# Freeing PSUM slots at their last read, turning the maxima of later groups one piece later, and loading the second maxima by ScalarE's queue

## The chip, the cores and the metric

One Trainium2 chip, 8 cores. Each core runs the same program on its own part: cores 2b and 2b + 1 share sequence b of four, and each of the two makes the outputs of every other block of 128 tokens. No data goes between cores. The metric is the time of one execution on the device in microseconds (us), as the slowest core shows it.

## The reference, cut to what matters

Input x is 4 sequences x 1024 tokens x 128 features, in float32. Four layers follow, each with a residual sum:

```
x = x + time_and_channel_mix(norm(x))     # recurrent mix, then a gated MLP
x = x + experts(norm(x))                  # 8 experts, the best 2 of a token
x = x + attention(x)                      # 16 heads of 8 features
x = x + experts(norm(x))
```

The attention is where the change lies:

```
xn = norm(x) * gamma + beta
q, k, v = xn @ Wq.T + bq, xn @ Wk.T + bk, xn @ Wv.T + bv      # 16 heads x 8
attn = q @ k.T / sqrt(8) + rel            # rel: interpolated position bias
attn = where(later key, -inf, attn)
out = softmax(attn) @ v @ Wo.T + bo
```

## The kernel before

Each core computes the first layers for all 1024 tokens of its sequence, and the attention's queries and the last layer for its own 512. The program is one file of instruction streams, one for each engine, and each engine runs its own stream in order. They are held together by semaphores: `e.wait_ge(s, n)` stands in an engine's queue until `s` has reached `n`.

**The attention stage** (about 135 to 227 us of the profile) is cut into 8 *groups*, numbered `u` from 0 to 7: two halves of the own queries (256 each) times four groups `g` of four heads. Queries of the first half see the keys of the first 512 tokens, those of the second half all 1024. Since a softmax needs a maximum for each row first, each group passes twice over its products of queries and keys:

- *Pieces*: TensorE multiplies queries by keys into a PSUM bank of 128 x 512 (line 1287), and VectorE reduces each row to its maximum (line 1369 where the causal mask is added on the way, line 1372 elsewhere). A group has 6 pieces in the first half and 14 in the second.
- *Parts of the maxima*: VectorE splits the negated maxima into two bf16 numbers in small steps (1423, 1427, then 1429, the "second step").
- *The turn* ("max"): TensorE transposes those (1293) into a PSUM bank, ScalarE copies them to SBUF (1439), and a transfer of 4 KB puts them into the rows 110 and 111 of the queries (1245, `QL` for the lower keys, and a second one to `QU` for the upper keys in the second half). So the next product subtracts the maximum by itself.
- *Scores*: TensorE multiplies keys by queries again with those rows (1317, and a mask by 1321), two banks to a *unit*. ScalarE takes the exponential (1452). There are 3 units to a group in the first half, 7 in the second. Four steps later TensorE multiplies by the values (1334), ScalarE copies the result out (1468), TensorE turns it (1345), and VectorE divides by the sum (1398, 1401).

The second half's part of the input needs its own norm ("centre" 269, "variance" 284, the norm's steps 311 to 318), its keys (product 1142, ScalarE's bf16 copy 1146, VectorE's three steps 1152, 1155 and 1157 that split the rest) and its queries (1162, ScalarE 1168 and 1169, VectorE 1174, 1176, 1178). They are woven into the pieces of groups 0 to 2. Their three bf16 parts are laid out by transfers: keys by SyncE (1213, six of 128 KB), lower queries by GpSimd and upper queries by SyncE (1224, six of 64 KB each). The first piece of the second half waits for all of them.

**The order** is made by a short planner: a list `events`, in which `make_pieces` lays pieces down and hangs the other steps on the number of the piece (table `entry`, and `turn_at` for the turn of a group's maxima). TensorE, VectorE and ScalarE all walk that list, each taking its own part of every event.

**The ring.** Everything that goes through PSUM banks 5, 4 and 0 in turn (pieces, turns of maxima, keys, queries, the bias, turned outputs) has a running number. TensorE writes to number n once the user of that bank before it, number n - 3, is free. What says so is this function before the change, and in it only the maxima have a signal of their own; all others count on `free`, which VectorE raises in its order:

```python
def slot_free(no):
    kind, u, _, _ = ringed[no]
    return {"max": (A["mxt"], u + 1)}.get(kind, (A["free"], freed[no]))
```

For keys and queries VectorE raises `free` by an instruction of its own behind its three steps.

SyncE's queue in this stage reads, in order: the maxima of group 0, the second half's keys, the maxima of group 1, the upper queries, and the maxima of groups 2 to 7.

Of the kernel before, what the change touches and what calls it, by code (L numbers as in the profile page):

```python
# [100 lines left out]
def build(nc, x, w, out):  # L101
    with ExitStack() as ctx:
# [8 lines left out]
        bank = [pair[i // 2][:, i % 2, :] for i in range(8)]  # L111
# [855 lines left out]
        def cut_work(n, dt=F32):  # L967
# [35 lines left out]
        last_unit = [max(n for n, (v, _, _) in enumerate(UNITS) if v == u) for u in range(len(GROUPS))]  # L1003
        entry = {3: [("centre", 1)], 5: [("variance", 1)], 8: [("norm", 1)], 9: [("values", 0)], 11: [("keys", 1)],
                 13: [("queries", 1)], 14: [("values", 1)], 17: [("bias", 0)]}
        events, made, late_maxima = [], [0], []

        def make_pieces(upto):

            while made[0] < min(upto, len(pieces)):  # L1010
                n = made[0]
                events.extend((kind, 0, arg) for kind, arg in entry.get(n, ()))
                events.append(("piece", *pieces[n]))
                made[0] += 1
                final = made[0] == len(pieces)
                for u, at in enumerate(last_piece):
                    for i in range(PARTS):
                        if n == at + 1 + i // 2 or final and at + 1 + i // 2 > n:
                            events.append(("part", u, i))
                    turn_at = at + 2 + MAX_LATER  # L1020
                    if n == turn_at:
                        events.append(("max", u, 0))
                    elif final and turn_at > n:
                        late_maxima.append(u)
# [33 lines left out]
        for ev in events:  # L1058
# [8 lines left out]
            ("pe", ("pv", "turn_out", "turn_att", "proj")), ("dve", ("turn_out", "turn_att", "proj")), ("act", ("copy_out",)))}  # L1067
        by_act = ('max',)
        ringed = [ev for ev in numbered if ev[0] in RINGED]
        freed = list(itertools.accumulate(kind not in by_act for kind, *_ in ringed))  # L1070

        def slot_free(no):

            kind, u, _, _ = ringed[no]
            return {"max": (A["mxt"], u + 1)}.get(kind, (A["free"], freed[no]))
        pack_no = {}
# [163 lines left out]

        def sp_maxima(e, u):
            half, g = GROUPS[u]
# [114 lines left out]
        def dve_attention(e, items):  # L1357
            for kind, u, arg, no in items:
                half, g = GROUPS[u]
                if kind in RINGED and kind not in by_act:  # L1360
                    bk = bank[bank_of[no]]
                    e.wait_ge(A["ready"], no + 1)
# [15 lines left out]
                elif kind == "keys":  # L1378
                    dve_keys(e, arg, bk)
                    e.sem_inc(A["free"], 1)  # L1380
                elif kind == "queries":
                    dve_queries(e, arg)
                    e.sem_inc(A["free"], 1)
                elif kind == "bias":
# [48 lines left out]
        def act_attention(e, items):  # L1433
            for kind, u, arg, no in items:
                if kind == "max":
                    if u >= 2:
                        e.wait_ge(nm_ld[u - 2], 16 * (1 + GROUPS[u - 2][0]))
                    e.wait_ge(A["ready"], no + 1)
                    e.activation(MXT[u % 2][0:NMAX, :], bank[bank_of[no]].bitcast(BF16)[0:NMAX, 0:HQ], ACT.Copy)\
                        .then_inc(A["mxt"], 1)  # L1440
                elif kind == "keys":
                    act_keys(e, arg, bank[bank_of[no]], (A["ready"], no + 1))
# [65 lines left out]
        def _(e):  # L1508
# [16 lines left out]
            sp_upper_bias(e)  # L1525
            sp_maxima(e, 0)
            sp_keys(e, 1)
            sp_maxima(e, 1)
            sp_upper_queries(e)
            for u in range(2, len(GROUPS)):  # L1530
                sp_maxima(e, u)
            for c in range(NOWN // TC):
# [112 lines left out]
        def _(e):  # L1645
            tm.dve_prepare(e)
            for stage, c in woven(
# [12 lines left out]
                stage(e, c)  # L1660
            dve_attention(e, numbered[1:body])
            for stage, c in woven(
# [129 lines left out]
```

## Time and profile before

| | us |
|---|---|
| median of 3 runs | 263.31 |
| the three runs | 262.67, 263.31, 273.46 |
| the profiled execution | 263.46 |
| its span on the slowest core (5) | 261.4 |
| spans of the other cores | 258.4 to 260.7 |
| TensorE busy on core 5 | 225.9 (86%) |
| VectorE busy | 197.0 (75%) |
| ScalarE busy | 168.4 (64%) |
| GpSimd busy | 59.2 (23%) |

Time is counted from the first instruction of the core's span. The 2 us between span and execution are start and end. A busy share is a mean over stages with different limits; what a wait costs is to be read at its place in the chain.

### The profile page before, as it was taken

Reading aid. Unit: us, or ns where it says so; the run is one execution under the profiler, and the core shown is the slowest. Engines: PE = TensorE matmul, PEld = TensorE weight load, DVE = VectorE, ACT = ScalarE, POOL = GpSimd, SP = SyncE. Lnnn points to the kernel's source line nnn. Section 1 sums busy time; section 2 is a strip of 40 time slices with the busy share of each in tenths; the row PEclk is TensorE's granted clock in tenths of the full one; section 3 lists DMA queues with packets and bytes.
Section 4 is the critical chain, followed back from the end, with each engine's and each line's share of the span. In section 5 each row is a group of like instructions: output and inputs, shape, how many; then the busy total and the mean of one; then the engine's idle time right before and its main releaser. Section 6 shows DMA issues by size and latency. Waiting matters only on the chain.

```text
span 261.4 us, 4355 instructions; the slowest of 8 cores (258.4 to 261.4 us)
## 1 busy us (share of the span) xinstructions
PE 225.9 (86%) x1478; PEld 156.0 (60%) x1478; DVE 197.0 (75%) x490; ACT 168.4 (64%) x298; POOL 59.2 (23%) x70
## 2 busy tenths in 40 slices
PE   2799678789699999999778576999899989999895
PEld 1466355658586776767544244555354556778894
DVE  0675899863864989898897898898887734378985
ACT  3677938596476785598641445555565689687683
POOL 1013174652322001699500063000000001001000
PEclk9997958799799999999999999999999999999999
DMA  5980000000000008811451054000000000000001
GB/s 111 318 278 0 1 1 3 0 0 0 0 3 0 1 0 94 229 45 43 132 135 51 14 143 100 3 0 5 4 0 3 2 5 0 4 0 3 0 0 43
DMA packets 8938, 11.59 MB, mean 44 GB/s; under 512 B 932, under 2 KB 7108, under 8 KB 8660
## 3 DMA queue, kind: packets, MB, share of 16 engines
q1 hardware_dynamic: 8172, 10.65, 15.6%
q0 software_dynamic: 336, 0.46, 0.8%
q8 instruction: 12, 0.20, 0.3%
q10 hardware_dynamic: 408, 0.20, 0.3%
q14 instruction: 10, 0.08, 0.1%
HBM read 6.77 MB, written 0.26 MB: 27 GB/s over the span
## 4 chain that ended last, share of the span: by engine, by line
PE 54%; DVE 20%; ACT 11%; issue 8%; DMA 6%; SPq 0%; DVEq 0%; ACTq 0%
PE pair L1334 7%; PE pair L1317 6%; PE pair L1287 5%; DVE work L838 4%; PE pair L408 3%; PE pair L808 3%; PE pair L615 3%; PE pair L809 3%; PE pair L810 3%; DVE gated_lo L856 2%; PE pair L879 2%; DMA QL<-work 2%; DVE work L1369 2%; PE pair L880 2%; PE pair L886 2%
## 5 line engine op out<-in xcount | busy, mean ns | idle before, releaser
L1452 ACT ACTIVATE under_gated<-pair 128x1024 f32<-128x1024 f32 x40 | 40.3, 1023 | 19.7 <-PE pair L1317 19.5
L828 ACT ACTIVATE work<-pair,c_f 128x512 f32<-128x512 f32 (+1 forms) x64 | 33.3, 576 | 11.3 <-DVE work L838 7.3
L1369 DVE CUSTOM_DVE_ANT_0 work<-pair,c_at 128x512 bf16<-128x512 f32 (+1 forms) x64 | 32.6, 553 | 7.0 <-PE pair L1287 6.2
L838 DVE TENSOR_TENSOR work<-work,pair 128x1024 f32<-128x1024 f32 (+1 forms) x32 | 30.5, 952 | 5.1 <-PE pair L819 3.2
L808 PE MATMUL pair<-h_hi,w_hi 128*128 128x512 f32 (+1 forms) x64 | 24.1, 377 | 1.0 <-ACT work L828 1.0
L1287 PE MATMUL pair<-KK,QL 110*128 110x512 bf16 (+1 forms) x64 | 20.0, 356 | 4.0 <-DVE work L1369 2.8
L845 ACT ACTIVATE gated_hi<-work 128x1024 fp32r<-128x1024 f32 x16 | 16.9, 1059 | 9.7 <-PE pair L886 5.5
L1317 PE MATMUL pair<-QL,KK 112*128 112x256 bf16 (+1 forms) x128 | 22.0, 260 | 0.9 <-DMA QL<-work 0.9
L1334 PE MATMUL pair<-under_gated,VS 128*32 128x256 f32 (+1 forms) x384 | 22.3, 350 | 0.1
L809 PE MATMUL pair<-h_lo,w_hi 128*128 128x512 f32 (+1 forms) x64 | 21.6, 337 | 0.0
L810 PE MATMUL pair<-h_hi,w_lo 128*128 128x512 f32 (+1 forms) x64 | 21.6, 337 | 0.0
L1372 DVE TENSOR_REDUCE work<-pair 128x1 f32<-128x512 f32 x32 | 20.4, 683 | 1.4 <-PE pair L1287 1.4
L856 DVE TENSOR_TENSOR gated_lo<-work,gated_hi 128x1024 fp32r<-128x1024 f32 x16 | 21.3, 1338 | 0.1
L688 POOL TENSOR_TENSOR h_lo<-H,h_hi 128x256 fp32r<-128x256 f32 x2 | 1.9, 943 | 78.8 <-ACT h_hi L684 78.8
L408 PE MATMUL pair<-H,KK 128*128 128x256 f32 x48 | 17.1, 529 | 0.0
L408 PEld LDWEIGHTS pair<-H,KK 128*128 128x128 f32 x48 | 13.2, 280 | 4.4 <-issue 1.0
L808 PEld LDWEIGHTS pair<-h_hi,w_hi 128*128 128x128 f32 x64 | 12.1, 189 | 4.6 <-ACT work L828 1.5
L879 PE MATMUL pair<-gated_hi,w_hi 128*128 128x512 f32 x32 | 14.2, 443 | 0.7 <-ACT gated_hi L845 0.6
L1317 PEld LDWEIGHTS pair<-QL,KK 112*128 112x128 bf16 x128 | 11.5, 98 | 5.0 <-DMA QL<-work 1.1
L1334 PEld LDWEIGHTS pair<-under_gated,VS 128*32 128x32 f32 x384 | 9.8, 109 | 7.3 <-issue 3.2
L1321 PE MATMUL pair<-c_bits 128*128 128x128 bf16 x64 | 13.2, 219 | 0.0
L1287 PEld LDWEIGHTS pair<-KK,QL 110*128 110x128 bf16 x64 | 5.9, 98 | 11.9 <-DVE work L1369 6.0
(209 smaller groups left out, 532.9 us busy)
## 6 DMA issues: line engine op xcount, KB each, us to landing
QL<-in_W SPq DMA_DIRECT2D x2, 1024.0 KB, 10.1
KK<-in_key_rows SPq DMA_DIRECT2D x1, 2048.0 KB, 17.0
KK<-under_h SPq DMA_DIRECT2D x12, 128.0 KB
QL<-under_own_gated SPq DMA_DIRECT2D x12, 80.0 KB
c_at<-in_at SPq DMA_DIRECT2D x1, 641.0 KB, 13.2
c_cm<-in_cm SPq DMA_DIRECT2D x1, 640.0 KB, 9.6
X<-in_x SPq DMA_DIRECT2D x4, 128.0 KB, 4.3
QU<-under_own_gated SPq DMA_DIRECT2D x12, 40.0 KB
```

What stands on the lines that cost most here:

```text
L408: last = e.matmul(ps, self.WM[:, m, half, :], src, start=(half == 0), stop=(half == 1), skip_group_check=True)
L808: e.matmul(ps[:, k, :], w1_hi[:, ex, ks], h_hi[:, at], start=True, stop=False)
L809: e.matmul(ps[:, k, :], w1_hi[:, ex, ks], h_lo[:, at], start=False, stop=False)
L810: m = e.matmul(ps[:, k, :], w1_lo[:, ex, ks], h_hi[:, at], start=False, stop=True)
L828: ins = e.activation(self.room.r[s % 2][:, k, :], self.z_ps[s % 2][:, k, :], ACT.Relu, bias=at_col["b1"][:, ex * HB + k:ex * HB + k + 1])
L838: e.tensor_tensor(self.room.gated[s % 2], self.room.r[s % 2], self.g_ps.unsqueeze(1).to_broadcast([P, HB, self.width]), ALU.mult).then_inc ...
L856: e.tensor_tensor(self.room.lo[:, s % NHG], self.room.gated[s % 2], self.room.hi[:, s % NHG].bitcast(F32), ALU.subtract).then_inc(made, 1)
L1287: m = e.matmul(bk[:, c0:c0 + n], query_columns(half, g, j, k0 >= CH, slot * P, P)[0:MAX0], KK[0:MAX0, g, j, k0:k0 + n], start=True, stop=T ...
L1317: m = e.matmul(ps[:, c0:c0 + n], KK[0:ROWS, g, j, kb * P:(kb + 1) * P], query_columns(half, g, j, kb >= 4, q0, n)[0:ROWS], start=True, sto ...
L1334: m = e.matmul(PVB[32 * j:32 * j + 32, q0:q0 + n], VS[:, g, v0:v0 + 32], PR[unit_no[u, arg, i] % NPR][:, b, c0:c0 + n], start=(kb == 0), s ...
L1369: ins = e.tensor_tensor_reduce(dump[no % 2][i][:, 0:n], bk[:, c0:c0 + n], at_col["mask"][:, CH - n:], 1.0, 1e8 * NEG, ALU.add, ALU.max, dst)
L1452: e.activation(PR[n % NPR], s_ps[n % 2][:, :, :], ACT.Exp).then_inc(A["exps"], 1)
```

## The change

Five edits, all in the attention stage:

1. The "centre" and "variance" steps of the second half's norm hang on pieces 4 and 6 in place of 3 and 5.
2. The slots of the second half's keys and queries no longer count on `free`. The keys' slot is free after VectorE's first step (`k_split` at 4), the queries' slot after ScalarE's copies (`q_f32` at 2): from there on nobody reads PSUM.
3. VectorE takes its steps on keys, and those on queries, one piece later than the list has them. The other engines keep the list's order.
4. The turn of the maxima of groups 2 to 6 stands one piece later in the list (`turn_at`). With it their place in the ring moves by one.
5. The 4 KB transfer of group 1's maxima is issued by ScalarE right behind its copy, and no longer by SyncE, where the upper queries now follow the keys.

```diff
-        entry = {3: [("centre", 1)], 5: [("variance", 1)], 8: [("norm", 1)], ...
+        entry = {4: [("centre", 1)], 6: [("variance", 1)], 8: [("norm", 1)], ...
...
-                    turn_at = at + 2 + MAX_LATER
+                    turn_at = at + 2 + MAX_LATER + (u >= 2)
...
-        by_act = ('max',)
+        by_others = ('max', 'keys', 'queries')
         ringed = [ev for ev in numbered if ev[0] in RINGED]
-        freed = list(itertools.accumulate(kind not in by_act for kind, *_ in ringed))
+        freed = list(itertools.accumulate(kind not in by_others for kind, *_ in ringed))
+
+        by_vector = list(numbered[1:body])
+        for kind in ("keys", "queries"):
+            at = next(i for i, ev in enumerate(by_vector) if ev[0] == kind)
+            ev = by_vector.pop(at)
+            after = next(i for i in range(at, len(by_vector)) if by_vector[i][0] == "piece")
+            by_vector.insert(after + 1, ev)
...
-            return {"max": (A["mxt"], u + 1)}.get(kind, (A["free"], freed[no]))
+            return {"max": (A["mxt"], u + 1), "keys": (A["k_split"], 4), "queries": (A["q_f32"], 2)}.get(kind, (A["free"], freed[no]))
...
                 elif kind == "keys":
-                    dve_keys(e, arg, bk)
-                    e.sem_inc(A["free"], 1)
+                    dve_keys(e, arg, bank[bank_of[no]])
                 elif kind == "queries":
                     dve_queries(e, arg)
-                    e.sem_inc(A["free"], 1)
...
                     e.activation(MXT[u % 2][0:NMAX, :], bank[bank_of[no]].bitcast(BF16)[0:NMAX, 0:HQ], ACT.Copy)\
                         .then_inc(A["mxt"], 1)
+                    if u == 1:
+                        copy_maxima(e, u)
...
-            sp_maxima(e, 0)
+            copy_maxima(e, 0)
             sp_keys(e, 1)
-            sp_maxima(e, 1)
             sp_upper_queries(e)
             for u in range(2, len(GROUPS)):
-                sp_maxima(e, u)
+                copy_maxima(e, u)
...
-            dve_attention(e, numbered[1:body])
+            dve_attention(e, by_vector)
```

`copy_maxima` is `sp_maxima` under another name. Below, line numbers of the changed kernel are some 7 higher in this stage.

VectorE around the second half's keys and queries, before. `ISA` is the masked maximum of a piece (L1369) and what reads its result; L1152 to L1157 are the keys' steps, L1174 to L1178 those of the queries, L1429 the second step on group 1's maxima.

```order
228 L1152 SCALAR_TENSOR_TENSOR XP<-pair,c_first,under_h 128x512 [waits at_k_split,at_k_hi,at_ready]
229 L1155 CAST under_h<-XP 128x512 [waits at_k_split]
230 L1157 TENSOR_TENSOR under_h<-XP,under_h 128x512 [waits at_k_split]
231 L1369 ISA work<-pair,c_at 128x256 [waits at_free,at_ready]
...
235 L1369 ISA work<-pair,c_at 128x512 [waits at_free,at_ready]
...
238 L1174 TENSOR_TENSOR XP<-XP,c_cm 128x256 [waits at_q_f32,at_ready]
239 L1176 CAST c_cm<-XP 128x256 [waits at_q_split]
240 L1178 TENSOR_TENSOR c_cm<-XP,c_cm 128x256 [waits at_q_split]
241 L1369 ISA work<-pair,c_at 128x512 [waits at_free,at_ready]
242 L1369 ISA work 128x1
243 L1429 SCALAR_TENSOR_TENSOR work<-work 128x2x4 [waits at_n3c]
```

The same place of VectorE now (L1159 to L1164 the keys, L1181 to L1185 the queries, L1434 the second step):

```order
228 L1376 ISA work<-pair,c_at 128x256 [waits at_free,at_ready]
...
232 L1159 SCALAR_TENSOR_TENSOR XP<-pair,c_first,under_h 128x512 [waits at_k_split,at_k_hi]
233 L1162 CAST under_h<-XP 128x512 [waits at_k_split]
234 L1164 TENSOR_TENSOR under_h<-XP,under_h 128x512 [waits at_k_split]
235 L1376 ISA work<-pair,c_at 128x512 [waits at_free,at_ready]
...
238 L1376 ISA work<-pair,c_at 128x512 [waits at_free,at_ready]
...
240 L1181 TENSOR_TENSOR XP<-XP,c_cm 128x256 [waits at_q_f32]
241 L1183 CAST c_cm<-XP 128x256 [waits at_q_split]
242 L1185 TENSOR_TENSOR c_cm<-XP,c_cm 128x256 [waits at_q_split]
243 L1434 SCALAR_TENSOR_TENSOR work<-work 128x2x4 [waits at_n3c]
```

A piece of group 1 (two of 256 columns) went ahead of the keys' steps, and one of group 2 ahead of the queries'.

TensorE around the turn of group 5's maxima, before. L1293 is that turn, L1317 scores, L1334 the product with the values of group 4, L1345 the turn of group 3's output, L1287 pieces.

```order
454 L1287 MATMUL pair<-KK,QL 128x512 x2
455 L1317 MATMUL pair<-QL,KK 128x256 x2
456 L1287 MATMUL pair<-KK,QL 128x512
457 L1293 MATMUL pair<-c_bits,work 8x128 x2
458 L1317 MATMUL pair<-QL,KK 128x256 x2
459 L1334 MATMUL pair<-under_gated,VS 32x256 x8
460 L1345 MATMUL pair<-c_cm,X 128x128 x2
461 L1287 MATMUL pair<-KK,QL 128x512
```

The same place now (each line number is 7 higher):

```order
454 L1294 MATMUL pair<-KK,QL 128x512 x2
455 L1324 MATMUL pair<-QL,KK 128x256 x2
456 L1294 MATMUL pair<-KK,QL 128x512
457 L1324 MATMUL pair<-QL,KK 128x256 x2
458 L1341 MATMUL pair<-under_gated,VS 32x256 x8
459 L1352 MATMUL pair<-c_cm,X 128x128 x2
460 L1294 MATMUL pair<-KK,QL 128x512
461 L1300 MATMUL pair<-c_bits,work 8x128 x2
```

The turn went behind half a unit of scores, the product with the values, the turned output and a piece.

## Rows read from the trace of the kernel before

**Rows 1.** Spans: core, us, mean granted clock of TensorE, the slowest core.

```profile
core 5: 261.4 us, clock 0.967
```

**Rows 2.** Busy us of each engine by stretch, core 5, with clock, DMA share, GB/s.

```profile
150.00:155.00 5.00, 3.13 (x21) 2.07 (x21) 4.86 (x19) 1.74 (x7) 2.48 (x5) 1.00 0.49 141
155.00:160.00 5.00, 3.61 (x33) 2.16 (x30) 4.78 (x20) 3.33 (x4) 4.17 (x6) 1.00 0.61 124
160.00:165.00 5.00, 4.02 (x51) 2.44 (x52) 3.62 (x16) 2.04 (x3) 0.00 (x0) 1.00 0.23 55
165.00:182.00 17.00, 16.72 (x182) 9.45 (x180) 15.15 (x44) 10.10 (x14) 0.00 (x0) 1.00 0.01 2
182.00:188.00 6.00, 4.98 (x53) 2.27 (x52) 5.46 (x20) 3.27 (x5) 0.00 (x0) 1.00 0.01 1
```

**Rows 3.** The chain that ended last, core 5: start, us, what.

```profile
149.30 0.76 DVE XP L1152
...
150.64 0.71 PE pair L1162 x2
...
154.88 0.38 ACT work L1439
...
155.28 5.49 DMA QL<-work
...
160.82 0.28 PE pair L1317
```

**Rows 4.** SyncE's queue in order of time, core 5: start, us, line, what.

```profile
149.23 3.94 SPq L1213 DMA_DIRECT2D KK<-under_h  x6
...
156.00 3.91 SPq L1224 DMA_DIRECT2D QU<-c_cm  x6
```

**Rows 5.** Core 3: a step of its chain, and TensorE's product behind it.

```profile
158.78 3.41 DMA QU<-c_cm
...
162.44 0.38 PE L1287 MATMUL pair<-KK,QL 110*128 110x512 bf16 x1 [0.40 <-DMA QU<-c_cm]
```

**Rows 6.** TensorE in order of time, core 5; in brackets idle before, its releaser.

```profile
150.64 0.70 PE L1162 MATMUL pair<-H,c_at 128*128 128x256 f32 x2 [1.61 <-DVEq L1380]
...
159.66 0.27 PE L1293 MATMUL pair<-c_bits,work 128*8 128x128 bf16 x2 [1.01 <-DVE work L1429]
160.82 0.28 PE L1317 MATMUL pair<-QL,KK 112*128 112x256 bf16 x1 [0.89 <-DMA QL<-work]
...
163.16 0.38 PE L1287 MATMUL pair<-KK,QL 110*128 110x512 bf16 x1 [0.17 <-issue]
...
186.68 0.27 PE L1293 MATMUL pair<-c_bits,work 128*8 128x128 bf16 x2 [0.65 <-DVE work L1429]
...
199.89 0.27 PE L1293 MATMUL pair<-c_bits,work 128*8 128x128 bf16 x2 [0.64 <-DVE work L1429]
```

**Rows 7.** Waits in total, core 5: waiting, waited for, us, times, longest.

```profile
PE pair L1293 <- DVE work L1429: 3.6, 5, 1.0
```

**Rows 8.** VectorE in order of time, core 5.

```profile
141.52 0.69 DVE L1369 CUSTOM_DVE_ANT_0 work<-pair,c_at 128x512 bf16<-128x512 f32 x1 [1.21 <-PE pair L1287]
...
149.30 0.75 DVE L1152 SCALAR_TENSOR_TENSOR XP<-pair,c_first,under_h 128x512 f32<-128x512 f32 x1 [0.72 <-PE pair L1287]
...
154.26 0.16 DVE L1429 SCALAR_TENSOR_TENSOR work<-work 128x8 bf16<-128x8 f32 x1
...
161.53 0.42 DVE L1369 CUSTOM_DVE_ANT_0 work<-pair,c_at 128x256 bf16<-128x256 f32 x1 [0.80 <-PE pair L1287]
...
188.69 0.21 DVE L1398 RECIPROCAL work<-pair 128x8 f32<-128x8 f32 x1 [0.95 <-PE pair L1345]
```

**Rows 9.** ScalarE's transfers of the first half's queries: shortest, median, longest issue; all three.

```profile
L1224 ACTq DMA_DIRECT2D QL<-c_tm x3: 628/665/1082, 125.5 to 127.2; - x3
...
125.46 2.43 ACTq L1224 DMA_DIRECT2D QL<-c_tm  x3
```

**Rows 10.** Packets, MB and share of ScalarE's DMA queue, 127 to 128 us.

```profile
q10 hardware_dynamic: 130, 0.06, 21.2%
```

More of the change, by code:

```diff
@@ L1003, in build @@
         last_unit = [max(n for n, (v, _, _) in enumerate(UNITS) if v == u) for u in range(len(GROUPS))]
-        entry = {3: [("centre", 1)], 5: [("variance", 1)], 8: [("norm", 1)], 9: [("values", 0)], 11: [("keys", 1)],
+        entry = {4: [("centre", 1)], 6: [("variance", 1)], 8: [("norm", 1)], 9: [("values", 0)], 11: [("keys", 1)],
                  13: [("queries", 1)], 14: [("values", 1)], 17: [("bias", 0)]}
@@ L1239, in sp_upper_queries, with copy_maxima @@
                 query_rows(e, 1, p, QU, A["u_ld"])
-        def sp_maxima(e, u):
+        def copy_maxima(e, u):
             half, g = GROUPS[u]
@@ L1359, in dve_attention @@
                 half, g = GROUPS[u]
-                if kind in RINGED and kind not in by_act:
+                if kind in RINGED and kind not in by_others:
                     bk = bank[bank_of[no]]
```

## The prediction

> **What bounds the kernel now.** I read first the spans of the cores [rows 1]. The kernel's time is that of the slowest core, here core 5, and the others lie close, so a gain counts only if all of them have it. Then I read the busy time by stretch [rows 2] for the attention stage, which is all the change touches. TensorE's clock is granted in full throughout, so times may be moved without scaling. The stage has three parts. From 150 to 160 VectorE is the full engine (4.86 and 4.78 of 5 us) and TensorE waits for it. From 160 to 165 neither is full: 3.62 and 4.02 of 5. From 165 on TensorE is full (16.72 of 17 us), except from 182 to 188, where VectorE has 5.46 of 6 us and TensorE 4.98.
>
> The chain of waits [rows 3] says how the 160 to 165 hole comes about. It runs from the second half's keys on VectorE (149.30) to the queries' product on TensorE (150.64), over the part of the second group's maxima to ScalarE's copy of the turned maxima (154.88), then 5.49 us of one 4 KB transfer, and ends in the scores at 160.82. The transfer is long because it stands on SyncE's queue behind six key transfers issued from 149.23 [rows 4]. The six upper-query transfers in turn stand behind it, from 156.00 for 3.91 us. On core 3 those are what ends last: the last one takes 3.41 us to land, and TensorE waits 0.40 us for it before the first piece of the second half [rows 5].
>
> **The change, part by part.** I number the groups 0 to 7.
>
> *Centring one piece later.* Before, VectorE has read pieces 0 to 2 of group 0 and waits 1.21 us, most of it while TensorE does the centring [rows 8]. Now piece 3 stands ahead of centring. It fills 0.61 us of that wait (the pace of a 512-column piece: [rows 8] shows 0.69 for the instruction, overlapping the next by 0.08). Centring itself starts one product later, about 0.23 us. VectorE should come to group 1 some 0.4 us earlier. The norm's own chain on ScalarE starts 0.23 us later, but its result is read only in VectorE's turn. Bounds: 0 (the norm's chain takes the place of the wait) to 0.6. I take 0.4.
>
> *Keys and queries.* VectorE waits 0.72 us at 149.30 for ScalarE's key copy, which itself needs the key product [rows 8]. Now piece 5 of group 1 is read in that time. Its product follows the key product on TensorE, so it is not ready for the first 0.3 us, and 0.4 is left. No instruction is added or dropped: the three steps on keys, the three on queries and the pieces are the same work, done without a hole up to the second step on group 1's maxima at 154.26. The 1.61 us that TensorE waits before the queries' product [rows 6] shrinks, since the slot is now free after the first key step and not after VectorE has got past the third. But TensorE is not the bound there, so I cost that at nothing: cover is VectorE's queue, which has two pieces and the key steps to do meanwhile. If the cover were gone it would cost at most the 1.61 us. The queries' slot is freed by ScalarE, which is done before VectorE comes to it. Together with centring, group 1's maxima are 0.8 us earlier: ScalarE's copy at 154.1 in place of 154.88.
>
> *The second maxima on ScalarE's queue.* The transfer is issued at about 154.5. ScalarE pays for the issue: three such took 0.63, 0.67 and 1.08 us [rows 9]. Its exponentials of unit 0 are queued behind it, and start at 155.2 where they started at 155.27, so this is paid out of the 0.8 us, and nobody waits for it. What does it take to land? The nearest rows are 5.49 us (same bytes, SyncE's queue, traffic) and, for ScalarE's queue, the three issued from 125.46 while keys of the first half were on SyncE's queue: 130 packets of the queue moved between 127 and 128, within 2.5 us of the first issue [rows 9, 10]. The transfer here has some ten packets. I take 3 us, bounds 2 and 5.5. It is there at about 157.5.
>
> *Third maxima one piece later.* TensorE stood at 158.65 (159.66 less the 1.01 us it waited for VectorE [rows 6]). With VectorE 0.8 earlier it comes to the same place at 157.8. Now the scores of unit 3 are next, and by then their maxima have landed: the 0.89 us of waiting at 160.82 goes. Then piece 4 of group 3 follows, so VectorE, which finished piece 3 at 160.73 (161.53 less 0.80 idle [rows 8]), finishes it at 159.9 and goes on at once. The transposes still wait, but beside VectorE's work. What is late next is piece 5, whose slot is free only after piece 3 at 159.9. VectorE gains 0.8 and 0.8. TensorE takes piece 5 at 159.9, then half a unit of scores and the 1.0 us of products with the values, and is ready for the second half's first piece at about 161.6, where core 3 had it at 162.44 [rows 5] and core 5 at 163.16 [rows 6]. So 1.5 us, if the upper queries are there.
>
> *The upper queries.* They are issued from about 152.9, behind the keys and no longer behind the maxima: 3 us earlier. With 3.41 us after the last issue they would land by 160.3. But three stretches of [rows 2] give 5 us x (141 + 124 + 55) GB/s = 1.6 MB, and this traffic had a thin place (124 GB/s) only where SyncE's queue waited. At 141 GB/s from 150.2 it takes 11.3 us and ends near 161.5, or somewhat before that where it is denser; with an allowance for the semaphore, 161.5 to 162. That may take back up to 0.4 us of the 1.5. So the early part gives **1.3 us**, bounds 0.5 and 1.6.
>
> *Later turns of groups 2 to 6.* Where TensorE waits for the second step on a group's maxima, it now does scores, values, the turn of an output and a piece first. Beside groups 1 and 2 there are two such places, 0.65 us at 186.68 and 0.64 us at 199.89 [rows 6]. At the first, VectorE is the full engine, and one could think that it only hands the time over. But 2 us later VectorE waits 0.95 us for that very turned output [rows 8], so TensorE's delay comes back to it, and taking it away moves both. TensorE's waits for that second step are five in all, 3.6 us [rows 7]: groups 1, 2, 5, 6 and the last. Groups 3 and 4 have none, so they give nothing. The last group's turn is not moved. The turned maxima come about 1.5 us later on ScalarE and SyncE, and are wanted by scores more than 5 us after: no wait. The ring shifts by one slot, so that two pieces on, TensorE waits for piece 4's reader where it waited for the turned output's reader, about as early. Gain **0.65 + 0.65 = 1.3 us**, bounds 0 and 1.8 (0.9 each, the turned output also being free of the transposes ahead of it).
>
> *Carry.* From 165 on TensorE has 16.72 of 17 us and everything behind is in order on it, so a gain at 162 stays. The sum is 1.3 + 1.3 = 2.6 us. The profiled execution took 263.46 us, which gives 260.9. It lies 0.15 above the median of the three runs, 263.31, and on that footing the forecast is **260.7 us**.
>
> **A rule against it.** ScalarE's queue moved 130 packets within 2.5 us of the first issue, beside SyncE's key traffic [rows 9, 10], and this speaks for a fast landing. The Trainium skill ("DMA: Bandwidth & Descriptors", section "Issuing engines are not separate DMA queues") says that transfers of all issuing engines run on the same 16 engines and interleave, and that another issuer saves only the time of the issue. By that rule the maxima gain nothing on ScalarE's queue, which is the first rival below; the same page's section on queues and rings lets each engine take turns between the queues, by which the forecast would hold.
>
> **The rivals.**
> A. *The load takes as long from the other queue.* It is issued at 154.5 and takes 5.49 us, so lands at 160.0. Scores then start 0.8 us earlier than 160.82, and the transposes, which now stand behind them and no longer in the wait, cost 0.2: the early part gives 0.6, and the sum is 1.9, so 261.4 us. For it: the traffic is the same, and now the upper queries are in it as well. Against: [rows 9, 10].
> B. *The late turns give nothing.* From 182 to 188 VectorE is 91% busy; if the ring's shift makes TensorE wait for it elsewhere, only the early 1.3 us stays: 262.0 us. Against: the 0.95 us of VectorE's waiting [rows 8].
> C. *More than the sum.* Each late turn gives 0.9, the early part 1.6, and fewer waits of core 5 at 163: 3.6 us, 259.7.
> D. *Slower.* The maxima's few packets come behind all of the query and key traffic on each engine, which now runs without a pause. In place of 154.5 + 3 they land when that ends, at 161.5 or later. The scores of unit 3 now stand ahead of piece 4, so VectorE starves as well. The point from which this is slower than before is a landing at 160.82 + 1.3 = 162.1, or 7.6 us after the issue. With 9 us: 163.5, 2.7 us late, less 1.3 later, so 1.4 slower, 264.7. For it: before, 4 KB already took 5.49 us. Against: it was in line behind six transfers of 128 KB on its own queue, and now has none.
>
> **How the numbers follow.** Forecast (gain of 2.2 to 3.2) 0.53, A 0.16, B 0.14, C 0.09, D 0.06, and 0.02 for a gain beyond C's. The range takes in the forecast, A and B with the spread of a median of a few runs, some 0.4 us, and most of C: **259.4 to 262.5**. About 2% (5.3 us) is what a measurement of this kernel can tell from no change. All waits that the change can touch (0.8 + 0.8 + 0.89 + 1.8) add up to less than that. So faster by over 2% has 0.03, slower by over 2% needs D with 12 us of landing, 0.02, and 0.95 is left.
>
> **What would show it.** In the profile of the changed kernel: VectorE's wait of 0.72 before the key step gone and a piece ahead of it; the queries' product on TensorE after a wait of under 1.2 us; ScalarE's copy of the second maxima 0.8 us earlier against the norm that precedes it; that transfer landing in about 3 us; no wait for it at the scores of unit 3; waits of 0.65 before the transposes of groups 5 and 6 gone, the one of the last group still there; and TensorE full from 162 to 165. It is wrong if the second maxima take 5 us or more (A, D), if TensorE waits longer than 0.5 us for the upper queries, or if the time from the first piece of the second half to the last score has not shrunk by about 1.3 us (B).

## The result and the profile after

The changed kernel took 266.61 us (median of 7 runs, 264.48 to 279.71), the kernel before 263.17 (7 runs). Medians are over all runs; the ratios, here and below, leave out runs in which a die was disturbed. The ratio is **1.0104 [1.0076, 1.0132]**: 1% slower, where 1% faster was forecast (260.7 us, range 259.4 to 262.5). The profiled execution took 266.61 us, against 263.46 before.

The spans of the cores after, slowest core 4, where [rows 1] had 261.4 us on core 5:

```profile
core 3: 260.5 us, clock 0.961
core 4: 264.6 us, clock 0.961
```

Core 4's attention stage begins at the same time as core 5's did before (138.48 and 138.40 us), so its rows can be laid beside those of before. Busy time by stretch on core 4 after, columns as in [rows 2]:

```profile
150.00:155.00 5.00, 3.76 (x27) 2.49 (x27) 4.69 (x16) 2.00 (x7) 3.27 (x6) 1.00 0.58 144
155.00:160.00 5.00, 2.55 (x23) 1.54 (x23) 4.92 (x19) 3.08 (x3) 3.38 (x5) 1.00 0.66 141
160.00:165.00 5.00, 4.14 (x28) 1.81 (x28) 1.55 (x8) 1.40 (x2) 0.00 (x0) 0.53 0.15 35
165.00:182.00 17.00, 16.75 (x183) 9.69 (x179) 14.23 (x40) 8.72 (x13) 0.00 (x0) 0.94 0.00 1
182.00:188.00 6.00, 4.84 (x55) 2.58 (x54) 4.44 (x17) 3.08 (x4) 0.00 (x0) 1.00 0.01 3
```

Two things are new. From 155 to 160 TensorE is busy for 2.55 us, where it was 3.61. And from 160 to 165 its granted clock is 0.53 in place of 1.00: TensorE looks fuller (4.14 against 4.02), but does 28 matmuls where it did 51. The stretch in which the gain was to be collected ran mostly at 1.2 GHz, half of 2.4, and so it was on the other cores: on all eight the granted clock falls to 0.50 behind the load.

The chain that ended last, core 4 after (start, us, what), against [rows 3]:

```profile
153.78 0.29 PE pair L1300 x2
154.06 0.02 issue
154.09 0.38 ACT work L1444
154.47 0.02 issue
154.49 6.32 DMA QL<-work
160.81 0.05 issue
160.85 0.39 PE pair L1324
...
163.38 1.86 PE pair L1341 x16
165.24 0.54 PE pair L1294
```

ScalarE's copy comes at 154.09 in place of 154.88, as forecast. The load that follows takes 6.32 us, not 3 and not 5.49, and the scores start at 160.85, where they started at 160.82. Behind them 16 products with the values take 1.86 us, which take 1.00 at full clock. The queues of SyncE, ScalarE and GpSimd on core 4 after, against [rows 4, 9], one fence each:

```profile
148.84 3.94 SPq L1220 DMA_DIRECT2D KK<-under_h  x6
152.82 4.68 SPq L1231 DMA_DIRECT2D QU<-c_cm  x6
```

```profile
154.49 0.70 ACTq L1252 DMA_DIRECT2D QL<-work  x1
```

```profile
151.73 3.54 POOL L1231 DMA_DIRECT2D QL<-c_cm  x6 [20.48 <-ACT XP L1176]
```

The maxima (ScalarE, 154.49) are issued behind all six key transfers, four or five of the lower queries and two or three of the upper ones. TensorE in order of time, core 4 after, against [rows 5, 6]:

```profile
149.85 0.70 PE L1169 MATMUL pair<-H,c_at 128*128 128x256 f32 x2 [1.21 <-DVE XP L1159]
...
153.78 0.27 PE L1300 MATMUL pair<-c_bits,work 128*8 128x128 bf16 x2 [1.24 <-DVE work L1434]
...
157.47 0.38 PE L1294 MATMUL pair<-KK,QL 110*128 110x512 bf16 x1
160.85 0.39 PE L1324 MATMUL pair<-QL,KK 112*128 112x256 bf16 x1 [3.01 <-DMA QL<-work]
...
161.93 0.38 PE L1300 MATMUL pair<-c_bits,work 128*8 128x128 bf16 x2
...
163.31 1.94 PE L1341 MATMUL pair<-under_gated,VS 128*32 128x256 f32 x16
165.17 0.61 PE L1294 MATMUL pair<-KK,QL 110*128 110x512 bf16 x1
...
183.45 0.39 PE L1324 MATMUL pair<-QL,KK 112*128 112x256 bf16 x2 [1.16 <-DMA QU<-work]
```

Before, TensorE had waited 1.01 us, done a turn, and waited 0.89 us [rows 6]. Now the turn (161.93) stands behind the load, and the idle time is one piece of 3.01 us. The first piece of the second half waits for the upper queries on no core (before, 0.2 to 0.5 us on five cores), but starts at 165.17. A wait of 1.16 us is new at 183.45, on every core: group 4's maxima. The waits before the turns of groups 5 and 6 are gone. In total, core 4 after, against [rows 7]:

```profile
PE pair L1300 <- DVE work L1434: 1.9, 2, 1.2
```

VectorE on core 4 after, against [rows 8]:

```profile
149.04 0.75 DVE L1159 SCALAR_TENSOR_TENSOR XP<-pair,c_first,under_h 128x512 f32<-128x512 f32 x1
...
153.47 0.16 DVE L1434 SCALAR_TENSOR_TENSOR work<-work 128x8 bf16<-128x8 f32 x1
...
162.03 0.42 DVE L1376 CUSTOM_DVE_ANT_0 work<-pair,c_at 128x256 bf16<-128x256 f32 x1 [2.04 <-PE pair L1294]
...
165.82 0.69 DVE L1379 TENSOR_REDUCE work<-pair 128x1 f32<-128x512 f32 x1 [2.09 <-PE pair L1294]
```

The 0.72 us before the keys' first step is gone and the second step of group 1 is 0.79 us earlier; then VectorE starves twice for 2 us.

Where the 3.1 us went (span 261.4 to 264.6) shows when the span is cut at five marks: VectorE's last sum ahead of the stage, the second half's key product, ScalarE's copy of group 1's maxima, VectorE's first piece of the second half, the last turn, the end. Times in us, each from the start of a row; the last two columns are experiments 4 (the wait filled with other products) and 9 (the fastest kernel) below.

| stretch | before, core 5 | after, core 4 | experiment 4, core 0 | experiment 9, core 5 |
|---|---|---|---|---|
| last sum to key product | 8.95 | 8.49 | 8.49 | 8.48 |
| to the copy of group 1's maxima | 7.53 | 7.12 | 7.12 | 7.12 |
| to the first piece of the second half | 8.69 | 11.73 | 9.51 | 7.97 |
| to the last turn | 47.84 | 48.11 | 47.40 | 46.27 |
| to the end | 50.0 | 50.7 | 50.6 | 49.9 |
| sum | 123.0 | 126.1 | 123.1 | 119.8 |

### The profile page after: what moved, and what is told of

Same layout as the page of the kernel before. It is cut to its first block, busy times and chain, and to the rows that moved or that the text cites. A ratio compares the mean times of both kernels' runs of the same rounds, so it can differ in the third digit from the quotient of the medians.

```text
span 264.6 us, 4348 instructions; the slowest of 8 cores (260.5 to 264.6 us)
## 1 busy us (share of the span) xinstructions
PE 226.7 (86%) x1474; PEld 155.9 (59%) x1478; DVE 197.1 (75%) x490; ACT 168.6 (64%) x298; POOL 59.4 (22%) x70
## 4 chain that ended last, share of the span: by engine, by line
PE 48%; DVE 25%; ACT 10%; issue 8%; DMA 5%; SPq 1%; another core or an unknown queue 1%; DVEq 0%; ACTq 0%
PE pair L1341 7%; PE pair L1324 5%; DVE work L838 5%; PE pair L1294 4%; PE pair L408 3%; DVE gated_lo L856 3%; PE pair L615 3%; PE pair L808 3%; DVE work L1376 3%; DMA QL<-work 2%; ACT work L828 2%; PE pair L809 2%; PE pair L810 2%; DVE work L1379 2%; DMA c_tm<-in_tm 2%
## 5 line engine op out<-in xcount | busy, mean ns | idle before, releaser
L1324 PE MATMUL pair<-QL,KK 112*128 112x256 bf16 (+1 forms) x128 | 23.1, 269 | 4.2 <-DMA QL<-work 3.0
L1294 PE MATMUL pair<-KK,QL 110*128 110x512 bf16 (+1 forms) x64 | 21.4, 372 | 2.7 <-DVE work L1376 1.6
L1341 PE MATMUL pair<-under_gated,VS 128*32 128x256 f32 (+1 forms) x384 | 23.2, 360 | 0.1
L408 PE MATMUL pair<-H,KK 128*128 128x256 f32 x48 | 15.3, 484 | 0.0
L408 PEld LDWEIGHTS pair<-H,KK 128*128 128x128 f32 x48 | 12.2, 257 | 3.5 <-issue 1.0
L1328 PE MATMUL pair<-c_bits 128*128 128x128 bf16 x64 | 13.6, 225 | 0.0
L273 PE MATMUL pair<-X,c_first 128*128 128x256 f32 x16 | 6.9, 533 | 7.2 <-DMA c_first<-in_first 4.9
## 6 DMA issues: line engine op xcount, KB each, us to landing
c_at<-in_at SPq DMA_DIRECT2D x1, 641.0 KB, 12.6
```

Of the source, the lines that this page charges most:

```text
L408: last = e.matmul(ps, self.WM[:, m, half, :], src, start=(half == 0), stop=(half == 1), skip_group_check=True)
L1294: m = e.matmul(bk[:, c0:c0 + n], query_columns(half, g, j, k0 >= CH, slot * P, P)[0:MAX0], KK[0:MAX0, g, j, k0:k0 + n], start=True, stop=T ...
L1324: m = e.matmul(ps[:, c0:c0 + n], KK[0:ROWS, g, j, kb * P:(kb + 1) * P], query_columns(half, g, j, kb >= 4, q0, n)[0:ROWS], start=True, sto ...
L1341: m = e.matmul(PVB[32 * j:32 * j + 32, q0:q0 + n], VS[:, g, v0:v0 + 32], PR[unit_no[u, arg, i] % NPR][:, b, c0:c0 + n], start=(kb == 0), s ...
```

## The experiments

Each was timed in 5 rounds beside the kernel before. Differences are against the changed kernel if nothing else is said.

**1. The load goes back to SyncE's queue, between keys and upper queries.**

```diff
-                    if u == 1:
-                        copy_maxima(e, u)
...
             sp_keys(e, 1)
+            copy_maxima(e, 1)
             sp_upper_queries(e)
```

> The changed kernel with edit 5 undone: SyncE issues group 1's maxima again, between the keys and the upper queries. Theory 1 (traffic: the 4 KB wait until what was issued before them on any queue has moved): the load is issued 0.9 us earlier than before and again takes 5 to 6 us, TensorE still waits 2 us or more for it in one piece, and the time stays 0.5 to 1% above before. Rival (ScalarE's queue is itself the slow one): the load takes clearly less than the 6.3 us of the changed kernel and the time falls 1 us or more below before.

264.33 against 263.89 us, ratio 1.0010 [0.9987, 1.0034]. The load takes 4.9 to 5.8 us, TensorE waits for it 1.6 to 2.5 us, and on seven of eight cores the clock falls about that wait. Neither expected time came: it is less than 0.5% above, and not 1 us below. So edit 5 carries 0.9 of the 1.0% of loss, but undoing it brings no gain: counted from the second half's key product, the load lands after 12.8 us on the mean of the cores, against 13.6 in the changed kernel and 13.1 before, and nowhere near the forecast.

**2. The turns go back (edit 4 undone).**

```diff
-                    turn_at = at + 2 + MAX_LATER + (u >= 2)
+                    turn_at = at + 2 + MAX_LATER
```

> The changed kernel with edit 4 undone: the turns of groups 2 to 6 stand where they stood. Theory 1 with theory 2 (one unbroken idle stretch of 3 us lets TensorE's clock fall to 1.2 GHz for some us, and group 4's later turn costs a wait of 1.2 us): the load still takes 6 us; the wait before it is split by the turn, the clock falls less often or on fewer cores, the 1.2 us at group 4 is gone and the two waits of 0.65 are back; 0 to 0.3% above before. Rival (the later turns are all of the loss): 0.5% or more below before.

265.85 against 263.89 us, 1.0069 [1.0044, 1.0095]. The load still takes 5.4 to 6.7 us and the clock falls on every core, though the turn stands between the waits again (1.01 us, then 0.6 to 2.1 us): the expectation that a split wait would spare the clock missed. The waits of 0.64 are back, the 1.16 is gone, and from the second half's first piece to the last turn it takes 47.5 us where the clock is back by then. The late turns are not the main cause: without them 0.7 of the 1.0% is left.

**3. The query transfers are held until ScalarE has copied the maxima.** SyncE and GpSimd both wait ahead of their six.

```diff
             query_rows(e, 0, 2, lower_queries(0), A["q_ld"])
+            e.wait_ge(A["mxt"], 2)
...
         def sp_upper_queries(e):
+            e.wait_ge(A["mxt"], 2)
```

> The changed kernel, and both SyncE's and GpSimd's transfers of the second half's queries wait until ScalarE has copied group 1's turned maxima. Theory 1: with only the keys ahead of it the 4 KB land in 2 to 3.5 us, no wait before the scores of unit 3, clock full throughout; the waits for the queries stay under 0.5 us; 0.4 to 0.8% below before. Rival (the queue is slow whatever the traffic): still 5 us or more and a time as the changed kernel's, 1% above before. Second rival (the held queries now come too late for the first piece of the second half): a new wait of 1 us or more there.

264.49 against 263.89 us, 1.0011 [0.9983, 1.0039]. This is the run that names the cause. On core 4 ScalarE issues the load at 154.49, to the hundredth as in the changed kernel. Its ten packets, core 4 of the changed kernel from 159 to 160 us (the only ones from 154 to 162), and core 4 here from 156 to 157:

```profile
q10 hardware_dynamic: 10, 0.00, 1.6%
```

```profile
q10 hardware_dynamic: 10, 0.00, 2.1%
```

The same issue, engine, queue and bytes: over the eight cores they move 1.8 to 2.3 us after the issue here, and 4.5 to 5.6 us after it there, and the load lands in 3.3 us against 6.1 on the mean. What differs is only when the queries were issued. The wait for the load shrinks to 0 to 0.23 us. No time is gained, because the queries, which were held, are what comes next (the second rival of the expectation). TensorE, core 4 here:

```profile
162.82 0.38 PE L1296 MATMUL pair<-KK,QL 110*128 110x512 bf16 x1 [1.80 <-DMA QU<-c_cm]
```

On five cores the clock falls behind that wait too.

**4. TensorE is kept at work through the wait.** Twelve products of 512 columns, whose results nobody reads, stand ahead of the wait for the load.

```diff
+                    if u == 1 and b == 0 and no_unit == first_unit[u]:
+                        e.wait_ge(A["exps"], no_unit - 1)
+                        for _ in range(12):
+                            e.matmul(s_ps[no_unit % 2][:, 0, :], query_columns(half, g, 0, False, 0, P)[0:MAX0],
+                                     KK[0:MAX0, g, 0, 0:CH], start=True, stop=True, skip_group_check=True)
```

> The changed kernel with 12 extra products of queries and keys (0.22 us each, written to the bank that the next scores overwrite) ahead of the wait for group 1's maxima, so TensorE is busy during the load. Theory 2 (part of the loss is the clock): the load takes 6 us as before, the clock stays at full on every core, the products behind it take half as long, and from the key product to the first reading of the second half it is 17.2 us rather than 18.6; about 1.3 us less than the changed kernel. Rival (the clock costs nothing, the load is all): 18.6 us and the changed kernel's time.

263.95 against 263.89 us, 1.0004 [0.9982, 1.0025]. The chain on core 0 here:

```profile
153.12 6.22 DMA QL<-work
...
160.87 1.00 PE pair L1346 x16
```

The load is as late as before (6.2 to 7.0 us where it was waited for), but behind it the clock stays at 1.00 on all eight cores and the products with the values take 1.00 us instead of 1.86. More work, and 1.0% less time: (1.0104 - 1.0004) x 263.9 = 2.6 us is what the low clock cost, give or take 0.9 by the two intervals. The rest, the late load and the 1.16 us, eats up the gain of the other edits.

**5. Edits 1 to 3 alone.** The diffs of experiments 1 and 2 together.

> Edits 1 to 3 alone: centring one piece later, slots freed at the last read, VectorE's key and query steps one piece later. Nothing else differs from the kernel before. Theory (the front's 0.9 us is real, and is given away because the 4 KB load lands when the traffic issued before it has moved, whenever ScalarE's copy is ready): ScalarE's copy of group 1's maxima 0.9 us earlier, the load longer by about as much or the upper queries awaited, and 0 to 0.3% below before; where the wait before the scores of unit 3 grows past 1.5 us the clock falls and the core loses 1 us or more. Rival (the front's gain is carried through): 0.3 to 0.4% below before on every core.

264.02 against 263.98 us, 1.0011 [0.9993, 1.0028]. The copy of the maxima comes 0.87 us earlier (8.49 + 7.12 against 8.95 + 7.53), and the load then takes 4.9 to 6.8 us (mean 5.7) where it took 4.0 to 5.6 (mean 5.0): it lands 12.6 to 14.3 us after the key product (mean 13.2), before 12.4 to 13.7 (mean 13.1). The copy that is 0.41 us nearer to the key product buys no earlier landing, only more idle time and, on six cores, the low clock. The expected limit of 1.5 us was wrong: on core 3 the clock fell with waits of 1.01 and 0.62 us and a turn between them, in a stretch (155 to 160) in which TensorE was busy for 3.08 of 5 us.

**6. The kernel before, with the turns of groups 5 and 6 alone moved.**

```diff
-                    turn_at = at + 2 + MAX_LATER
+                    turn_at = at + 2 + MAX_LATER + (u in (5, 6))
```

> The kernel before, with only the turns of groups 5 and 6 one piece later. The prediction's own term: 0.65 us each, so 1.3 us or 0.5% below before, the two waits gone and no new wait for a load. Rival (VectorE sets the pace there and the ring's shift gives a new wait): under 0.3 us.

262.80 against 263.98 us, **0.9956 [0.9935, 0.9978]**. Both turns on core 6 here, without a wait:

```profile
187.78 0.28 PE L1293 MATMUL pair<-c_bits,work 128*8 128x128 bf16 x2
...
200.37 0.28 PE L1293 MATMUL pair<-c_bits,work 128*8 128x128 bf16 x2
```

From the second half's first piece to the last turn it takes 46.6 us in place of 47.84: 1.2 us, where 1.3 were forecast.

**7. The kernel before, with the upper keys and queries waited for at their first reader** (the ninth piece) and not at the first piece. The wait for the upper keys' bias goes with them.

```diff
                     if (half, g, arg) == (1, 0, 0):
-                        e.wait_ge(A["k_ld"], 16 * 12)
                         e.wait_ge(A["q1_ld"], 16 * 6)
+                    if (half, g, arg) == (1, 0, 8):
+                        e.wait_ge(A["k_ld"], 16 * 12)
                         e.wait_ge(A["u_ld"], 16 * 6)
                         e.wait_ge(A["u_rel_ld"], 16 * 3 * HG + 16)
```

> The kernel before; only the wait for the second half's upper keys and upper queries stands ahead of the ninth piece of group 4, the first that reads them, and no longer ahead of its first piece. It takes away the waits of 0.2 to 0.5 us for the upper queries, but not the one for the 4 KB of maxima: 0.1 to 0.2% below before. If the upper queries were all that held the first piece: 0.3% or more on core 5.

263.55 against 263.98 us, 0.9992 [0.9970, 1.0015]. The waits for the upper queries are gone, but the load of the maxima (4.5 to 5.3 us) is still waited for. Alone it gives nothing that can be measured.

**8. The maxima first.** Edits 1 to 3, the split wait, the turns of groups 2, 5 and 6 (not 3 and 4) later, and SyncE issues group 1's maxima ahead of the keys.

```diff
             copy_maxima(e, 0)
-            sp_keys(e, 1)
             copy_maxima(e, 1)
+            sp_keys(e, 1)
             sp_upper_queries(e)
```

> Edits 1 to 3; SyncE issues group 1's maxima ahead of the second half's keys and the upper queries; the wait for upper keys and queries split as in the run before; turns of groups 2, 5 and 6 one piece later, those of 3 and 4 not. Traffic theory: nothing but GpSimd's lower queries is ahead of the 4 KB, they land in 2.5 to 3.5 us, no wait and no fall of the clock at the scores of unit 3, the keys and upper queries land before their first reader; early part 1.5 to 2 us, late turns 1.3 us: 1.1 to 1.3% below before. Rival (the load is slow for another reason than the traffic): 5 us again and no gain over before.

260.90 against 263.98 us, **0.9894 [0.9856, 0.9932]**. No wait for the load, clock 1.00 on all cores, 7.98 us from copy to the second half. The load lands in 2.6 to 2.7 us. The next load, group 2's behind the queries, is now waited for on six cores, 0.10 to 0.87 us. The front, the split wait and the turns of groups 5 and 6 gave +0.11, -0.08 and -0.44% by themselves (experiments 5, 7 and 6), so a rough estimate of 0.6% is left for the order of issue, with the turn of group 2. The order was not run alone.

**9. As 8, with group 2's maxima ahead of the upper queries too.**

```diff
             sp_keys(e, 1)
+            copy_maxima(e, 2)
             sp_upper_queries(e)
-            for u in range(2, len(GROUPS)):
+            for u in range(3, len(GROUPS)):
```

> As the run with the maxima ahead, and SyncE also issues group 2's maxima ahead of the upper queries. Theory (a 4 KB load lands when what is issued before it has moved, and SyncE's queue itself holds it back): the wait of 0.3 to 0.9 us at the first scores of group 2 that five cores showed goes, 1.3% below the kernel before. Rival (the upper queries now come too late for the ninth piece of group 4): a new wait there and no gain over the run before.

260.65 against 263.90 us, **0.9876 [0.9841, 0.9910]**, the fastest of all, though its interval overlaps that of 8. The waits of 8 for group 2's load are gone. SyncE's queue on core 5 here, and the stretch from 160 us:

```profile
147.60 7.70 SPq L1252 DMA_DIRECT2D QL<-work  x2
155.34 3.99 SPq L1220 DMA_DIRECT2D KK<-under_h  x6
160.31 0.66 SPq L1252 DMA_DIRECT2D QL<-work  x1
161.02 3.90 SPq L1231 DMA_DIRECT2D QU<-c_cm  x6
```

```profile
160.00:165.00 5.00, 4.84 (x59) 2.68 (x60) 4.13 (x16) 2.98 (x5) 0.00 (x0) 1.00 0.42 122
```

Counted from their product, the keys go out 6.4 us later than in the changed kernel, and nobody waits for them. TensorE is full from 160 on at full clock, with no wait for a transfer up to the end of the groups.

**10. The kernel before, with edit 5 alone.** ScalarE issues the load, SyncE's upper queries follow the keys.

> The kernel before with edit 5 alone: group 1's maxima by ScalarE's queue, the upper queries following the keys at once on SyncE's. Theory (traffic ahead): issued at the same time as before but with three or more upper-query transfers ahead of it, so it lands 6 us or more after its issue, TensorE waits 1.5 us or more in a piece, the clock falls on most cores, and the time is 0.4 to 0.9% above before. Rival (edit 5 hurts only together with the other edits): within 0.2% of before.

267.45 against 263.90 us, 1.0105 [1.0068, 1.0143]: edit 5 by itself loses as much as the whole change. TensorE, core 4 here:

```profile
160.04 0.28 PE L1317 MATMUL pair<-QL,KK 112*128 112x256 bf16 x1 [2.03 <-DMA QL<-work]
```

The load takes 4.9 to 6.7 us (mean 6.0, before 5.0), waits are 1.0 to 2.0 us, and in the profiled execution the clock fell behind them on two cores (0.66 from 160 to 165 on cores 5 and 6). The length of the wait does not say where: core 4 with 2.03 us kept 1.00, core 5 with 1.52 fell.

**11. Only SyncE's upper queries held**, GpSimd's lower ones not: the second added wait of experiment 3 alone.

> The changed kernel, with only SyncE's upper queries held until ScalarE has copied group 1's turned maxima; GpSimd's lower queries are not held. ScalarE's queue is kept, and the traffic ahead is that of the run with edit 5 undone. Traffic theory: lands 4 to 5.8 us after its issue as there, less than the 6.3 of the changed kernel, and a time within 0.3% of that run. Rival (ScalarE's queue is served late as such): 6 us or more and the changed kernel's 1% above before.

266.39 against 263.90 us, 1.0094 [1.0061, 1.0127]. The load's packets move 3.6 to 5.3 us after the issue, it lands after 4.7 to 6.4 us (mean 5.8), waits are 1.5 to 3.1 us, and the clock falls about them on seven cores. Experiment 3 differs from this one only in the lower queries, and its load lands in 3.3 us: they are worth about 2.5 us. The changed kernel differs only in the upper queries, and its load takes 6.1 us: they are worth 0.3 here. Experiment 10 against the kernel before gives them 1.0. Either way the upper queries are not what mainly stands in the way; the keys and the lower queries were there before the change too and suffice to hold the load back. The expected time missed: it was to be within 0.3% of experiment 1, and is 0.8% above it. Here SyncE issues its first upper queries at the same moment as the load, there behind it; whether that, ScalarE's queue or the clock on more cores makes the difference was not tested.

## Why the prediction was wrong

**The step that failed** is in the part on the second maxima: "I take 3 us, bounds 2 and 5.5. It is there at about 157.5." It measured 5.55 to 6.34 us on the eight cores, above the upper bound, and on core 4 was there at 160.81. Its premise was that 4 KB on a queue of its own pass by what stands on the others. Experiment 3 against the changed kernel shows that they do not: with equal issue time and queue, the packets move after 1.8 to 2.3 us with the keys ahead of them, and after 4.5 to 5.6 with the queries there too. The sizes agree roughly with a line that is served in order of issue, whoever issues. On core 4, 768 KB of keys, 4 or 5 times 64 KB of lower and 2 or 3 times 64 KB of upper queries, 1.2 to 1.3 MB in all, were issued by 154.49. At the 141 to 144 GB/s of the stretches from 150 to 160 they take 8 to 9 us, to some 158 to 159.5, and the ten packets move between 159 and 160. The size of the upper queries fits less well: two or three are 0.9 to 1.4 us at that rate, experiment 10 gives them 1.0, experiment 11 only 0.3. Nor does the trace show where the ten packets wait, so the order is what the runs show, and its mechanism is open. The two rows on which I chose 3 us [rows 9, 10] showed ScalarE's queue moving beside key traffic, but not how much of that had been issued ahead of it.

The rule that I set against the change held here. The Trainium skill ("DMA: Bandwidth & Descriptors", section "Issuing engines are not separate DMA queues") says that transfers share the same 16 engines whoever starts them, and that another issuer saves only issue time. The trace agrees: the issue at 154.49 waited for nothing on SyncE's queue, and the landing gained nothing. The same page's "Queues, rings and completion order" lets each engine take turns between its queues, packet by packet, from which I took that ten packets would move soon after the issue. The trace shows none of them before 159, so in this stage the measurement decides against what I made of it.

**Rivals.** A had the direction of the cause (the load as long as before), but still gave 261.4, since it let the load land 0.8 us earlier. Landing follows the traffic and not the issue: experiment 5, where it stays at 13.2 us after the key product (13.1 before) with the issue 0.41 us nearer to it. D had the mechanism, a load behind all query and key traffic, at 0.06. It set the point from which this is slower at 7.6 us after the issue. The load took 6.32 and the kernel was slower already, because two things stood in no rival:

- *The clock.* I read 1.00 throughout [rows 2] and took it that "times may be moved without scaling". That was core 5 alone: in the same profile the granted clock from 150 to 155 was 0.66 on core 1, 0.75 on core 2 and 0.72 on core 4, so it falls in this stage before the change already. The change itself makes one hole of 3.01 us out of two of about 1 us, by the 0.9 us that the front is earlier, by the load that is 0.8 us longer and by the turn no longer standing between them. Behind it the granted clock is 0.53 in the stretch from 160 to 165, and 0.94 in the next. Price by experiment 4: 2.6 us. The later turn is not needed for it: in experiment 2, with the turn in its old place, the clock falls on every core, in experiments 5 and 10 on six and two. Nor is one unbroken hole: experiment 5's core 3 fell with 1.01 and 0.62 us, while core 5 before kept 1.00 with 1.01 and 0.89. What decides it on a given core is not shown.
- *Group 4's turn.* "Wanted by scores more than 5 us after: no wait" was wrong for group 4. The load to the upper queries' rows is SyncE's second (issued 181.69 behind the copy of 180.66 and the load for the lower keys), and the scores that need it wait 1.16 us, till 183.45, on every core. Groups 3 and 4 had nothing to gain, so moving them could only cost.

**What held.** The front: 0.46 + 0.41 = 0.87 us, forecast 0.8. The queries' product waits 1.21 us instead of 1.61. ScalarE's issue hides (0.70 us, its exponential at 155.23). The turns of groups 5 and 6: 1.2 us, forecast 1.3 (experiment 6). The upper queries were waited for on no core, though that says little, since the load kept everybody longer. Of the front's 0.87 us nothing reached the end all the same, because the load behind it landed no earlier.

**The sum as measured**, slowest core against slowest core: front -0.87; load 0.83 longer, so that it lands where it did; from landing to the second half's first piece 5.0 us in place of 2.8, of which 2.1 is the clock (2.9 in experiment 4); from there to the last turn +0.27, made of about -1.6 (46.27 in experiment 9), +1.16, and about 0.7 of low clock; from there to the end +0.7. That is 3.1 us.

**What stays open** is the last 0.7 us. From VectorE's last sum to the end it takes 2.9 to 3.5 us after, and in experiments 2, 4 and 10, but 2.5 to 2.9 before and in all others. The output's two transfers, core 4 after and core 5 before, start and us on SyncE's queue:

```profile
261.06 1.16 SPq L1540 DMA_DIRECT2D out<-XP  x2
```

```profile
258.54 1.04 SPq L1534 DMA_DIRECT2D out<-XP  x2
```

Those four kernels are the ones in which ScalarE issues the load and SyncE's upper queries are not held, and in them the six upper-query issues take 4.5 to 5.6 us, against 3.9 before. In experiment 8 they take up to 5.3 us too, though, and its end is not longer. Why an order at 153 us should show at 261 was not found. Nor does the profiled execution of experiment 10, with six cores at full clock, explain all of its 1.05%; other executions may have had the clock fall on more cores.

## What to carry to other kernels

When a small transfer is late, count the bytes issued ahead of it on all queues, and put it ahead of them; giving it another queue moved its issue here, not its landing. Before making a stretch emptier for TensorE, look at the granted clock on every core and not on the slowest alone: where it falls already, more idle time can make what comes behind dearer. Delay a step only where its row shows a wait to be removed, and follow its result to the last transfer that carries it.

## What the runs showed of the hardware

- Ten packets of a 4 KB transfer on ScalarE's queue moved 1.8 to 2.3 us after issue with 768 KB of keys issued ahead (experiment 3), 3.6 to 5.3 with most of the lower queries too (experiment 11), and 4.5 to 5.6 with part of the upper queries as well (the changed kernel).
- About the end of an idle stretch of 3.01 us the granted clock of TensorE fell, to a mean of 0.53 from 160 to 165 us on core 4 (to 0.50, 1.2 GHz, at its lowest, as on every other core); sixteen products with the values took 1.86 us instead of 1.00. With twelve products in the idle stretch it stayed at 1.00. It also fell with idle times of 1.01 and 0.62 us (experiment 5, core 3), and did not with one of 2.03 (experiment 10, core 4).
- Extra matmuls of 2.75 us in a wait made the kernel 2.6 us faster than the same kernel without them.
